# Moving the clears of a push table and the copies of x from the first push to the gathers of x[dst]

**Profiler page.** The page is one execution under the profiler, slowest core; times in us unless marked ns, Lnnn a source line. Parts: engine busy times, 40 slices in busy tenths (PEclk is TensorE's granted clock), DMA queues, the critical chain, the costliest instruction groups (busy, mean ns, idle before and its releaser), DMA issues.

```text
span 5918.2 us, 39057 instructions
## 1 busy us (share of the span) xinstructions
PE 1733.2 (29%) x8303; PEld 1375.0 (23%) x8303; DVE 2673.2 (45%) x4574; ACT 782.7 (13%) x1610; POOL 4267.3 (72%) x3563
## 2 busy tenths in 40 slices
PE   5553423322432314332302332233233322230000
PEld 3332422221332313232301222222122212220000
DVE  8776434331221203121206776555466657775331
ACT  4452000000000000000001221111122212120000
POOL 6774677775777775777777776777577767764777
PEclk9776555555555555555555555666555555555555
DMA  5112434332222222222222222111111112212110
GB/s 170 38 38 60 91 62 82 59 57 31 27 27 21 21 8 44 21 27 21 14 18 62 73 70 63 41 49 50 40 50 49 49 42 61 61 50 68 47 42 14
DMA packets 293433, 283.74 MB, mean 48 GB/s; under 512 B 214186, under 2 KB 246224, under 8 KB 290176
## 3 DMA queue, kind: packets, MB, share of 16 engines
q0 software_dynamic: 245280, 63.27, 13.6%
q1 hardware_dynamic: 39888, 174.81, 8.3%
q10 hardware_dynamic: 8192, 44.96, 2.1%
HBM read 155.39 MB, written 135.17 MB: 49 GB/s over the span
## 4 chain that ended last, share of the span: by engine, by line
POOL 58%; issue 30%; DMA 6%; DVE 3%; PE 1%; POOLq 1%; ACT 0%; DVEq 0%; SPq 0%; ACTq 0%
POOL g L446 33%; POOL adds L473 20%; DMA adds<-xs,aidxst 5%; POOL out_dram L535 5%; PE m L777 1%; POOLq L473 1%; POOLq L469 0%; DMA st<-adds,idx 0%; PE tp L771 0%; DVE late L873 0%; DMA sums<-carry,cidx 0%; PE m L696 0%; DVE xc L1037 0%; DVE sq L1038 0%; DVE var L1039 0%
## 5 line engine op out<-in xcount | busy, mean ns | idle before, releaser
L473 POOL DMA_INDIRECT adds<-xs,aidxst x1176 | 1847.8, 1571 | 703.8 <-issue 557.9
L446 POOL DMA_INDIRECT g<-sums,idxst x1176 | 1216.4, 1034 | 381.6 <-issue 372.6
L771 PE MATMUL tp<-identx,srcst 128*128 128x128 f32 x1176 | 271.0, 395 | 1263.1 <-DVE srcst L867 1194.0
L777 PE MATMUL m<-xs 128*128 128x32 f32 x2352 | 510.5, 401 | 400.9 <-DVEq L1135 223.8
L777 PEld LDWEIGHTS m<-xs 128*128 128x128 f32 x2352 | 504.9, 332 | 413.3 <-DVEq L1135 230.6
L690 PE MATMUL tp<-identx,ah 128*128 128x128 f32 x784 | 180.7, 386 | 1119.2 <-DVE ah L1055 1119.2
L535 POOL DMA_INDIRECT out_dram<-g,idxst x392 | 398.0, 1015 | 150.2 <-issue 127.6
L771 PEld LDWEIGHTS tp<-identx,srcst 128*128 128x128 f32 x1176 | 195.6, 201 | 1331.9 <-issue 1199.6
L446 POOL DMA_INDIRECT g<-adds,idxst x392 | 409.7, 1045 | 124.8 <-issue 124.8
L696 PE MATMUL m<-hid,wts 128*128 128x512 f32 x448 | 314.5, 796 | 585.5 <-ACT hid L559 585.5
L446 POOL DMA_INDIRECT g<-in_x_dram,idxst x392 | 379.9, 969 | 128.7 <-issue 128.4
(11 more groups left out here) (195 smaller groups left out, 3778.5 us busy)
## 6 DMA issues: line engine op xcount, KB each, us to landing
adds<-late SPq DMA_DIRECT2D x24, 1048.0 KB, 4.0
adds<-dl ACTq DMA_DIRECT2D x28, 896.0 KB, 4.5
g<-adds SPq DMA_DIRECT2D x28, 896.0 KB, 4.6
dl<-adds SPq DMA_DIRECT2D x28, 896.0 KB, 4.6
sums<-late SPq DMA_DIRECT2D x56, 448.0 KB, 2.5
adds<-xs,aidxst POOLq DMA_INDIRECT x1176, 3.1
g<-sums,idxst POOLq DMA_INDIRECT x1176
e<-sums SPq DMA_DIRECT2D x42, 448.0 KB, 3.6
```

The costliest lines, as they stand in the source:

```text
L446: pool.indirect_dma_start(g[s][:, k * width:(k + 1) * width], None, tab, bass.IndirectOffsetOnAxis(idxst[s][:, k:k + 1], 0)).then_inc(g_fu ...
L473: pool.indirect_dma_start(adds[r][:, :], bass.IndirectOffsetOnAxis(aidxst[s][:, k:k + 1], 0), arow[s][:, k * F:(k + 1) * F], None, bounds_ ...
L771: ins = nc.tensor.transpose(dup[(s + q) % 2][:, u * P:(u + 1) * P], srcst[:, 4 * q + u:4 * q + u + 1].to_broadcast([P, P]), ident[:, :])
L777: ins = nc.tensor.matmul(m2[:, k * F:(k + 1) * F], sel[:, k * P:(k + 1) * P], amsg[:, k * F:(k + 1) * F], start=True, stop=True)
```

**Starting point.**

| what | value |
|---|---|
| time, median of 3 | 5930.76 us (5925.61 to 5933.65) |
| the profiled execution, its own time | 5919.94 us |
| its span | 5918.2 us |
| GpSimd busy | 4267.3 us (72%) |
| VectorE busy | 2673.2 us (45%) |
| ScalarE busy | 782.7 us (13%) |
| TensorE busy | 1733.2 us (29%) |
| chain that ended last | POOL 58%, issue 30%, DMA 6%, DVE 3% |

**Reference program.**

```python
h = relu(layernorm(x)); x = x + X3        # X: three times segment_sum(w * X[src], dst)
h = relu(layernorm(x)); x = x + sage2(h)  # two mean aggregations, each with two matmuls
h = relu(layernorm(x)); x = x + (1 + eps) * h + segment_sum(relu(h[src] + ea), dst)
h = relu(layernorm(x)); x = x + segment_sum(h[src] * w[:, None], dst)
# x: 100000 x 32, float32; 50000 edges, sorted by dst
```

**Change tried.** SyncE clears adds1 right after adds0, at the kernel's start, ahead of the stores of the gathered rows and without waiting for messages. ScalarE loads two blocks of x before its search rows of each chunk, and widens and stores them after these rows; the first push has no such loads, copies and stores any more. What is computed stays the same.

```diff
-            av = by_row[0].rearrange("(p n) f -> p (n f)", p=P)
-            for k in range(CLEARS):
-                sp.dma_start(av[:, k * ZW:(k + 1) * ZW], zeros).then_inc(adds_clear[0], 16)
-                sp.wait_ge(adds_clear[0], 16 * (k + 1))
+            for r in range(2):
+                av = by_row[r].rearrange("(p n) f -> p (n f)", p=P)
+                for k in range(CLEARS):
+                    sp.dma_start(av[:, k * ZW:(k + 1) * ZW], zeros).then_inc(adds_clear[r], 16)
+                    sp.wait_ge(adds_clear[r], 16 * (k + 1))
...
-            av = by_row[1].rearrange("(p n) f -> p (n f)", p=P)
-            for k in range(CLEARS):
-                sp.wait_ge(amsg_ready, k + 1)
-                sp.dma_start(av[:, k * ZW:(k + 1) * ZW], zeros).then_inc(adds_clear[1], 16)
...
+            def load_block(i, b):
+                act.dma_start(nx[b % 2], xv[:, bass.ds(i * (4 * W) + b * W, W)]).then_inc(nx_in[b % 2], 16)
+
+            def node_block(i, b):
+                s = b % 2
+                act.wait_ge(nx_in[s], i * 32 + 16 * (b // 2 + 1))
+                act.wait_ge(xz_out[s], i * 32 + 16 * (b // 2 + 1))
+                nc.scalar.activation(v3(xz[s][:, :], AROW)[:, :, 0:F], v3(nx[s], F), ACT.Copy).then_inc(xz_ready, 1)
+                act.wait_ge(xz_ready, i * 4 + (b + 1))
+                act.dma_start(node_rows[:, bass.ds(i * (4 * WA) + b * WA, WA)], xz[s][:, :]).then_inc(xz_out[s], 16)
+
+            act.wait_ge(xz_0, 2)
...
             with act.Fori(0, PAIRS) as i:
                 for c in range(2):
+                    load_block(i, 2 * c)
+                    load_block(i, 2 * c + 1)
                     for k in range(1, CC, 2):
                         act.wait_ge(row_ready, i * (2 * CC) + (c * CC + k + 1))
...
+                    node_block(i, 2 * c)
+                    node_block(i, 2 * c + 1)
...
                         if r == 0:
-                            load_block(i, 2 * s)
-                            load_block(i, 2 * s + 1)
                             root(ln_base[0], i, 2, s)
...
-                        if r == 0:
-                            node_block(i, 2 * s)
-                            node_block(i, 2 * s + 1)
```

More of the change, by code:

```diff
@@ L580, in _ @@
             xv = x.rearrange("(p n) f -> p (n f)", p=P)
[L583 to L591, removed]
             def load_block(i, b):
@@ L605, in _ @@
             act.wait_ge(xz_0, 2)
+            with act.Fori(0, PAIRS) as i:
+                for c in range(2):
+                    load_block(i, 2 * c)
+                    load_block(i, 2 * c + 1)
+                    for k in range(1, CC, 2):
+                        act.wait_ge(row_ready, i * (2 * CC) + (c * CC + k + 1))
+                        act.wait_ge(row_act, i * CC + (c * (CC // 2) + k // 2 + 1))
+                        row, spare = m2[:, (k % 4) * 512:(k % 4) * 512 + COLS], spare_a[k // 2 % 2]
+                        nc.scalar.activation(spare[0], row, ACT.Sign, bias=above_of[c][:, k:k + 1], scale=1.0, accum_out=le[c][:, k:k + 1])
+                        nc.scalar.activation(spare[1], row, ACT.Sign, bias=below_of[c][:, k:k + 1], scale=1.0,
+                                             accum_out=lt[c][:, k:k + 1]).then_inc(row_act, 1)
+                    node_block(i, 2 * c)
+                    node_block(i, 2 * c + 1)
             act.wait_ge(consts, 3)
```

**Outcome.** The edit saved 1.2% of the run time.

| what | before | after |
|---|---|---|
| time, median (range) | 5930.68 us (5925.61 to 5933.65), 4 runs | 5861.18 us (5856.69 to 5862.98), 4 runs |
| profiled execution, its own time | 5919.94 us | 5859.99 us |
| its span | 5918.2 us | 5858.3 us |
| first add of the first push starts | 566.8 us | 572.6 us |
| first push, first add to the read of its table | 857.4 us | 791.3 us |

The ratio is 0.9883, with a 95% interval from 0.9865 to 0.9900: faster by 69.5 us, with 59 to 80 us inside the interval.

What follows compares the result with a forecast made beforehand. The prediction took GpSimd to be the limit, through its queue of indirect adds in the first push and its issue in the gathers of x[dst]. Sum: 5930.8 - 60 + 8 = 5879 us, range 5862 to 5912.

Steps and rivals of the forecast that it cites:

- the gain of 60 us in the push: First push: without the moved traffic, 338 indirect adds each save 0.18 us of delayed landings, 60 us, all on the path.
- borrowed baseline: Second push, same indices without that traffic: 2.03 us an add, taken as the rate against 2.21 us in the first push.
- The loss of 8 us in the gathers: Gathers of x[dst]: 8 us charged for ScalarE's added work, late rows and edge-row stores delayed by SyncE's second clears.
- The forecast share: Gathers of x[dst]: 37 MB added raise the DMA share from 0.24 to perhaps 0.4, which should not slow the issue.
- The way to a slower kernel: Gathers and search: stage loses 70 us against 60 gained, giving 5941 us; chance of slower by over 0.2% 0.07.
- 60 us of delay: Gathers: SyncE's second set of clears delays the first edge-row stores by some 60 us; VectorE's buffers absorb some of it.
- bad case: Search: ScalarE holds up each chunk's matmuls 4 us, waits 2 us more, and VectorE stalls 40 us at the start; 5941 us.
- The two terms: The 60 us gained in the first push and the 8 us charged in the gathers.

**Why the prediction was right in its mechanism and wrong in its sizes.**

The change moved the clears of the second push table and ScalarE's loads, copies and stores of x from the first push to the gathers of x[dst]. The forecast was 5879 us, with a range from 5862 to 5912; measured were 5861.18 us, 0.8 us below that range, against 5930.68 us before: 69.5 us faster, where 52 us were forecast.

**The main cause, shown.** The first push is a queue of 392 indirect adds, each of which waits until the one two before it has landed. With the clears, loads and stores beside it, 41 adds waited for a late landing, 88.7 us in all; without them 5 waited, 7.1 us. The push fell from 857.4 to 791.3 us. Put back one at a time, the loads cost 21.7 us of this, the stores 25.6 us and the clears 16.8 us, and ScalarE's copies without transfers 0.2 us. So it was the transfers beside the adds, and not the computation, as the forecast said. Each of these figures is from a single trace; two traces of the kernel before differ by 2.9 us in this push.

The Trainium skill, in "DMA: Bandwidth & Descriptors", section "Issuing engines are not separate DMA queues", says that transfers that different engines start run on the same 16 DMA engines and interleave. The trace agrees in that the engines' transfers were not independent: GpSimd's adds landed as late as 7.8 us after their issue with the transfers of SyncE and ScalarE beside them, and after 3.8 us at most without. Section "Queues, rings and completion order" of that page adds that a DMA engine takes turns between queues a whole packet at a time; no run here varied the size of a packet.

**The step that failed: the gain of 60 us in the push.** It was sized as 338 adds times the 0.18 us between the two pushes' rates, 2.21 and 2.03 us an add. The direction was right; measured were 66.1 us, or 69.0 us against a second trace of the kernel before, so the term was 6 to 9 us too small. Of the 66.1 us the first 338 adds gave 63.3 us, and the last 54, which were left out of the sum, 2.8 us. The second push was a borrowed baseline and no clean one, and that its rate came so near was luck. Before the change the two pushes read, first and second, with count, busy time, mean duration and idle time (which includes the wait before the first add):

```profile
L473 POOL DMA_INDIRECT adds<-xs,aidxst x392 | 628.2, 1603 | 273.5 <-issue 184.8 <-DMA adds<-xs,aidxst 88.7
```

```profile
L473 POOL DMA_INDIRECT adds<-xs,aidxst x392 | 610.7, 1558 | 217.6 <-issue 185.1 <-DMA adds<-xs,aidxst 32.5
```

The second push has transfers of its own beside its adds (SyncE's 14 loads of 896 KB) and waits 32.5 us for landings, where the first push after the change waits 7.1 us. But its adds are shorter, 1558 against 1603 ns on average; this is 17.5 us over 392 adds that the change did not bring (GpSimd is busy for 627.5 us in the first push after it). The two errors nearly cancel: the first push after the change needs 2.02 us an add over 337 adds. Why the adds of the second push are shorter, no run here tells.

**The loss of 8 us in the gathers was too large.** GpSimd's gathers, from the first to the last start, took 503.1 and 506.1 us in two traces of the kernel before, 508.2 us after the change, and 506.5 to 509.2 us in the three kernels that were the changed one with ScalarE's copies, loads or stores put back: some 3 us. Where it lies shows in the traces: before one gather, the 226th, GpSimd stands for 4.7 to 6.8 us in these four kernels, and for 2.0 us in the kernel before and in those with only the clears or only ScalarE's part moved. The profile names nothing that ended this gap, so its cause stays open. Otherwise GpSimd's issue did bear the transfers, as forecast: a gather takes 974 ns on average, against 969 and 976 ns in the two traces before, with a DMA share of 0.49 instead of 0.24 over the stage. The forecast share was 0.4, from 37 MB added; the loads of x had been left out there, and the trace has 50 MB more in the stage (87.0 against 36.6 MB).

**The way to a slower kernel did not come about.** One part of it did: VectorE stood for 24.0 us behind an edge-row store that the second set of clears held up by 71.5 us. The forecast had 60 us of delay and, in its bad case, 40 us of standing. But the search had as much slack as the waits of VectorE had said: its waits for gathers fell from 45.2 to 13.2 us. ScalarE's copies at the end of each chunk did not make VectorE wait longer for ScalarE (5.3 us before, 4.6 us after). Its transfers may have: VectorE's waits for which the profile names no cause are 28.6 us instead of 13.1 us, 28.2 us with ScalarE's part alone moved and 13.4 us with the clears alone moved, all from 20 to 530 us.

**The range was too narrow at its lower end.** It left 17 us below the forecast and 33 above. The two terms together missed by 11 to 14 us on the same side (66 to 69 less 3, against 60 less 8). The other 3 to 6 us of the measured 69.5 lie in no term: behind the push, where nothing was changed, the kernel before took 4494.0 and 4501.2 us in its two traces, and 4494.4 us after the change. The sum was taken off the timed median, 5930.8 us, but its terms came from one profiled execution of 5919.94 us. A second one took 5935.14 us. With single traces that differ by 15 us a range 50 us wide should have been laid evenly around the forecast. The measured gain itself is known only to within 59 to 80 us.

**What to carry to other kernels.**

Where a queue of small dependent DMAs sets the pace, large plain transfers beside it cost time even at a DMA share of a third: 12 clears, 28 loads and 28 stores, some 51 MB, cost 66 us of 857. Move them to a stage that is bound by the issue of independent DMAs; with the same transfers there, that stage took some 3 us more in this kernel. To size such a move, look at the landing waits in the queue's own row (count and sum, less the issue time that comes back), not at the rate of a neighbouring stage that has transfers of its own and adds of another length.

**What the runs showed of the hardware.**

Bulk transfers leave the median landing of an indirect add alone (3.1 us in both kernels) and stretch a few: one add in ten waited, 2.2 us each on average. For the same bytes the loads from DRAM cost more than the stores (21.7 us for 28 loads of 448 KB, 25.6 us for 28 stores of 896 KB, 16.8 us for 12 stores of 1048 KB); as direction and size changed together, no run here tells which of them counts. The price goes neither by bytes alone nor by the number of transfers alone. The landing waits of the three kinds, each alone, add up to those of all together (81.7 and 81.6 us); the lengths of the push do so only in sum (64.1 of 66.1 us), as two kinds together cost up to 8 us more, and a third on top of them 6 us less, than alone. GpSimd's own time for an add changed with its company as well: 1601 ns on average with no bulk transfer beside it, 1621 ns beside the loads, 1579 ns beside the stores.

TensorE's granted clock was lower where the search stood. These are means over a stretch of 50 us and lie between the two levels, 1.2 GHz (0.50) and 2.4 GHz (1.00). From 113 to 163 us, where TensorE is busy for 17.33 instead of 29.99 us as VectorE stands for 24.0 us, it was 0.66, against 0.83 before the change. From 313 to 363 us, where the search catches up and TensorE is busy for 33.13 instead of 23.56 us, it was 0.88, against 0.74. GpSimd issued as many gathers in both stretches as before.
